# Attention and a quantised feed-forward block on one core: a ring of three PSUM banks, a new order of work, half of the normalisation on GpSimd

**Profile.** How to read it: one execution, slowest core, us unless ns; L and a number is a source line. 1 busy time by engine, 2 the same in 40 slices (tenths; PEclk the granted TensorE clock), 3 DMA queues, 4 the chain that set the end, 5 groups by cost and what they waited for, 6 DMA issues and landing times.

```text
span 1552.8 us, 18609 instructions
## 1 busy us (share of the span) xinstructions
PE 1478.1 (95%) x6774; PEld 722.5 (47%) x6774; DVE 794.3 (51%) x1143; ACT 658.0 (42%) x1189; POOL 217.5 (14%) x281
## 2 busy tenths in 40 slices
PE   7888788999999999999999999999999999999996
PEld 5555555544444444444444444444444444444442
DVE  4666666684464463463473463563463463563340
ACT  5676766424434433433433333433433333433344
POOL 1222222101101101101101101101101101101102
PEclk9899999999999999999999999999999999999999
DMA  5121212215755746746737737737737737737748
GB/s 173 61 72 68 75 62 68 64 46 96 148 96 106 146 86 118 144 75 129 142 66 137 139 61 148 136 58 148 134 64 149 131 60 149 135 56 149 144 84 163
DMA packets 44723, 166.42 MB, mean 107 GB/s; under 512 B 6416, under 2 KB 9232, under 8 KB 40336
## 3 DMA queue, kind: packets, MB, share of 16 engines
q0 software_dynamic: 25344, 92.29, 35.9%
q1 hardware_dynamic: 19200, 73.42, 17.0%
q10 hardware_dynamic: 144, 0.26, 0.1%
HBM read 65.28 MB, written 100.66 MB: 107 GB/s over the span
## 4 chain that ended last, share of the span: by engine, by line
PE 84%; DVE 8%; issue 5%; ACT 2%; POOL 0%; POOLq 0%; ACTq 0%; DVEq 0%
PE ps L470 45%; PE ps L526 25%; PE ps L413 2%; PE ps L381 2%; PE ps L631 2%; PE ps L409 2%; PE ps L414 2%; PE ps L616 2%; PE ps L403 1%; DVE w_gu L1101 1%; DVE xt L1025 1%; DVE h_all L1012 1%; DVE stats L1000 1%; PE ps L368 1%; ACT stage L790 1%
## 5 line engine op out<-in xcount | busy, mean ns | idle before, releaser
L470 PE MATMUL ps<-xt,w_gu 128*128 128x512 f16 x3528 | 789.2, 379 | 2.2 <-ACT temps L760 2.2
L470 PEld LDWEIGHTS ps<-xt,w_gu 128*128 128x128 f16 x3528 | 345.1, 98 | 417.3 <-ACT temps L760 3.0
L526 PE MATMUL ps<-w_d_all,h_all 128*128 128x512 f16 x1920 | 440.6, 379 | 5.6 <-ACT stage L790 5.6
L790 ACT ACTIVATE stage<-ps,pow 128x512 f32<-128x512 f32 x352 | 240.6, 687 | 407.2 <-PE ps L526 390.3
L343 POOL DMA_DIRECT2D out<-stage x176 | 152.4, 866 | 1097.1 <-ACT stage L790 1097.1
L526 PEld LDWEIGHTS ps<-w_d_all,h_all 128*128 128x128 f16 (+1 forms) x1920 | 187.1, 98 | 234.5 <-ACT stage L790 10.1
L1166 DVE TENSOR_TENSOR temps<-ps,temps 128x512 f32<-128x512 f32 x42 | 29.1, 692 | 236.0 <-PE ps L470 236.0
L777 ACT CAST h_all<-temps 128x512 f16<-128x512 f32 x42 | 25.8, 613 | 132.4 <-DVE temps L1185 132.4
L1171 DVE TENSOR_TENSOR temps<-ps,temps 128x512 f32<-128x512 f32 x42 | 29.1, 692 | 95.4 <-PE ps L470 95.4
L1175 DVE TENSOR_TENSOR temps<-ps,temps 128x512 f32<-128x512 f32 x42 | 29.0, 690 | 75.7 <-PE ps L470 75.7
L1179 DVE TENSOR_TENSOR temps<-ps,temps 128x512 f32<-128x512 f32 x42 | 28.9, 689 | 75.1 <-PE ps L470 75.1
(11 more groups left out here) (108 smaller groups left out, 1295.2 us busy)
## 6 DMA issues: line engine op xcount, KB each, us to landing
out<-stage POOLq DMA_DIRECT2D x176, 512.0 KB, 5.4
grid<-grids SPq DMA_DIRECT2D x136, 256.0 KB, 5.0
raw<-packed SPq DMA_DIRECT2D x22, 512.0 KB, 4.3
stage<-x SPq DMA_DIRECT2D x13, 512.0 KB, 3.6
out<-stage SPq DMA_DIRECT2D x13, 512.0 KB, 2.6
raw_d<-packed SPq DMA_DIRECT2D x12, 512.0 KB, 8.1
w_gu<-ctx SPq DMA_DIRECT2D x16, 128.0 KB, 2.1
w_gu<-x SPq DMA_DIRECT2D x3, 512.0 KB, 3.4
```

The costliest lines, as they stand in the source:

```text
L470: mm = pe.matmul(bank, w_gu[e][:, wp, w, P * j:P * j + P], xt[:, xb, xp, j, cols], start=(fresh and n == 0), stop=(n == 3 * J - 1), skip_g ...
L526: mm = pe.matmul(ps[:, 6 + oh, :], h, w, start=(n == 0), stop=(n == len(products) - 1))
L790: act.activation(stage[:, t % STAGES, NOUT * oh:NOUT * oh + NOUT], ps[:, 6 + oh, :], ACT.Copy, scale=pow2[:, 10:11]).then_inc(s_stage, 1)
```

**Old kernel.**

- time before, median of 3: 1557.01 us (1554.44 to 1559.08)
- the profiled execution's own time: 1554.79 us
- its span: 1552.8 us
- PE / DVE / ACT / POOL busy, share of the span: 95% / 51% / 42% / 14%
- ScalarE's normalisation (L682), 128 tiles of 128x256: 54.5 us busy, 499 ns each
- ScalarE's exponentials (L668), 128 tiles of 128x256: 58.9 us busy, 478 ns each
- the chain that ended last: PE 84%, DVE 8%, issue 5%, ACT 2%

**Task.**

```python
def xattn(pcd_up, pcd_down, Wq, Wk, Wv, Wskip):
    q = einsum('oc,bcn->bon', Wq, pcd_up)
    k = einsum('oc,bcm->bom', Wk, pcd_down)
    v = einsum('oc,bcm->bom', Wv, pcd_down)
    attention = softmax(einsum('bcn,bcm->bnm', q, k) / sqrt(C), axis=-1)
    return einsum('oc,bcn->bon', Wskip, pcd_up) + einsum('bnm,bcm->bcn', attention, v)

x = x + xattn(layernorm(x), ctx, Wq, Wk, Wv, Wskip)
h = layernorm(x)
x = x + (silu(h @ Wg.T) * (h @ Wu.T)) @ Wd.T      # inner size 2752
```

**Change tried.** The transposed probabilities, the keys and the blocks no longer have banks of their own: all go in turn through a ring of banks 4, 5 and 7 (`RING`), in the order in which TensorE uses them (`USES`), and each use waits for the reader of the use three before it. The transposed probabilities are copied bank by bank. The normalised input `xn` gets a third buffer, in `raw_d`. Each engine's work in a step is put in a new order, in which the transposes of batch i's first half end step i, and statistics of the input run one batch further ahead. The second half's probabilities are normalised by GpSimd; the first half's stay with ScalarE.

```diff
+def blocks_of_step(i, which):
+    k = i // 2
+    found = {
+        "sums": [(k - 2, T3), (k - 2, T4)] if i % 2 else [(k - 2, T1), (k - 2, T2)],
+        "between": [(k - 1, X21)] if i % 2 else [],
+        "after": [(k - 1, X22)] if i % 2 else [(k - 1, X11)],
+    }[which]
+    return [(q, u) for q, u in found if 0 <= q < B // 2]
+def uses_of_step(i):
+    uses = [("block", u) for w in ("sums", "between") for u in blocks_of_step(i, w)]
+    if i >= 1:
+        uses += [("probs", i - 1, 1, h) for h in range(2)]
+    uses += [("block", u) for u in blocks_of_step(i, "after")]
+    if i + 1 < B:
+        uses += [("keys", i + 1)]
+    if i < B:
+        uses += [("probs", i, 0, h) for h in range(2)]
+    return uses
+RING = [4, 5, 7]
+USES = [("keys", 0)] + [use for i in range(STEPS) for use in uses_of_step(i)]
...
-        xn = h_all[:, 0:2048].rearrange("p (s n) -> p s n", s=2)
+        xn = [h_all[:, 0:1024], h_all[:, 1024:2048], raw_d[:, :].bitcast(F32)]
...
@@ GpSimd
+            def normalize_probs(b):
+                pool.wait_ge(s_inv, 2 * b + 2)
+                for t in range(NTH):
+                    pr = prob[:, NTH + t, :]
+                    pn = pool.tensor_scalar(pr, pr, inv_total[:, 1, t:t + 1], None, ALU.mult)
+                pn.then_inc(s_prob1, 1)
...
             for i in range(1, STEPS):
-                k = (i - 1) // 2 - 1 if i % 2 else -1
+                k = (i - 3) // 2 if i % 2 else -1
                 if k >= 0:
                     blocks_of_x(k, T1)
                     blocks_of_x(k, T2)
-                if i + 1 < B:
-                    inverse_deviation(0, i + 1)
+                if i + 2 < B:
+                    inverse_deviation(0, i + 2)
                 if k >= 0:
                     blocks_of_x(k, T3)
                     blocks_of_x(k, T4)
+                if i < B:
+                    normalize_probs(i)
                 inverse_deviation(1, i - 1)
@@ TensorE
+            def bank_free(use):
+                n = NTH_USE[use] - len(RING)
+                if n < 0:
+                    return
+                kind, *of = USES[n]
+                if kind == "probs":
+                    b, f, h = of
+                    pe.wait_ge(s_prob_t_sb, 4 * b + 2 * f + h + 1)
+                elif kind == "keys":
+                    pe.wait_ge(s_vt_sb, of[0] + 1)
+                else:
+                    pe.wait_ge(s_xt_lo, NTH_UNIT[of[0]] + 1)
...
+            for i in range(STEPS):
+                if i < B:
                     energies(i, 0)
+                for unit in blocks_of_step(i, "sums"):
+                    block_transposed(unit)
+                if i >= 1:
                     values(i - 1, 0)
+                for unit in blocks_of_step(i, "between"):
+                    block_transposed(unit)
+                if i < B:
+                    energies(i, 1)
+                if i >= 1:
                     probs_transposed(i - 1, 1)
+                for unit in blocks_of_step(i, "after"):
+                    block_transposed(unit)
+                if i + 1 < B:
+                    keys_values(i + 1)
+                if i >= 1:
                     values(i - 1, 1)
+                if i < B:
+                    probs_transposed(i, 0)
@@ ScalarE
             def probs_out(b, f):
-                act.wait_ge(s_prob_t, 2 * b + f + 1)
-                act.copy(prob_t[:, f, :, :], ps_t).then_inc(s_prob_t_sb, 1)
+                for h in range(2):
+                    act.wait_ge(s_prob_t, 4 * b + 2 * f + h + 1)
+                    act.copy(prob_t[:, f, h, :], ring_bank(("probs", b, f, h))).then_inc(s_prob_t_sb, 1)
...
+            def step(i):
+                for unit in blocks_of_step(i, "sums"):
+                    block_hi(unit)
+                if i < B:
                     exponentials(i, 0)
+                    normalize_probs(i)
+                for unit in blocks_of_step(i, "between"):
+                    block_hi(unit)
+                if i >= 1:
                     probs_out(i - 1, 1)
+                if i % 2 == 0:
+                    for unit in blocks_of_step(i, "after"):
+                        block_hi(unit)
+                if i < B:
+                    exponentials(i, 1)
+                if i % 2 == 1:
+                    for unit in blocks_of_step(i, "after"):
+                        block_hi(unit)
+                if i + 1 < B:
                     keys_out(i + 1)
+                if i + 1 < B:
                     values_out(i + 1)
+                if i < B:
+                    probs_out(i, 0)
@@ VectorE
             def normalize(which, b):
                 dve.wait_ge(s_rstd[which], b + 1)
+                if which == 0 and b >= XNS:
+                    dve.wait_ge(s_att, 2 * (b - XNS) + 2)
...
             def step(i, meanwhile=None):
+                if i < B:
                     maxima(i, 0)
+                for unit in blocks_of_step(i, "sums"):
+                    block_lo(unit)
+                if i >= 2:
                     normalize(1, i - 2)
+                if i < B:
+                    inverse_total(i, 0)
+                if i >= 1:
                     add_attention(i - 1, 0)
+                if i + 2 < B:
+                    x_arrived(i + 2)
+                    row_stats(0, i + 2)
+                if i < B:
                     maxima(i, 1)
+                for unit in blocks_of_step(i, "between"):
+                    block_lo(unit)
+                if i % 2 == 0:
+                    for unit in blocks_of_step(i, "after"):
+                        block_lo(unit)
                 if meanwhile:
                     meanwhile()
+                if i < B:
+                    inverse_total(i, 1)
+                if i % 2 == 1:
+                    for unit in blocks_of_step(i, "after"):
+                        block_lo(unit)
+                if 1 <= i and i + 1 < B:
                     normalize(0, i + 1)
+                if i >= 1:
                     add_attention(i - 1, 1)
                     row_stats(1, i - 1)
```

More of the change, by code:

```diff
@@ L29 @@
 WARM_UP = 10
-EARLY = 1
 JW = 1024
@@ L49, in batch_of @@
     return 8 * (i // 8) + i % 8 // 2 + 4 * (i % 2)
-def units_of_step(i):
+def blocks_of_step(i, which):
     k = i // 2
[L55 to L58, removed]
+    found = {
[3 more added lines that the diff above has]
+    }[which]
     return [(q, u) for q, u in found if 0 <= q < B // 2]
@@ L63 @@
 LATE = [(6, T3), (6, T4), (7, X21), (7, X22), (7, T1), (7, T2), (7, T3), (7, T4)]
-UNITS = [u for i in range(STEPS) for u in units_of_step(i)] + LATE
+UNITS = [u for i in range(STEPS) for w in ("sums", "between", "after") for u in blocks_of_step(i, w)] + LATE
 NTH_UNIT = {u: n for n, u in enumerate(UNITS)}
-UNITS_BEFORE = [sum(len(units_of_step(j)) for j in range(i)) for i in range(STEPS + 1)]
+def uses_of_step(i):
[10 more added lines that the diff above has]
+USES = [("keys", 0)] + [use for i in range(STEPS) for use in uses_of_step(i)]
+NTH_USE = {use: n for n, use in enumerate(USES)}
+XNS = 3
 def build(nc, x, ctx_in, att_weights, packed, grids, scales, zeros, out):
@@ L128, in build, with ring_bank @@
         ps_e = [ps[:, 2 * f:2 * f + 2, :].rearrange("p b (t m) -> p (b t) m", m=M) for f in range(2)]
-        ps_t = ps[:, 4:6, :]
         ps_o = ps[:, 6, :]
         ps_m = ps[:, 7, :]
+        def ring_bank(use):
+            return ps[:, RING[NTH_USE[use] % 3], :] if use in NTH_USE else ps_m
         s_weights_in = sem("s_weights_in")
@@ L162, in build @@
         s_prob = sem("s_prob")
+        s_prob1 = sem("s_prob1")
         s_prob_t = sem("s_prob_t")
@@ L209, in wait @@
                 eng.wait_ge(s, count)
-        def stages(i):
-            return i < B, 1 <= i <= B, 2 <= i < B + 2, i + 1 < B
         @block.sync
@@ L268, in load_pair @@
                     load_grid(3 * p + 1, base_weight + 2)
+                if isinstance(p, int):
+                    sp.wait_ge(s_att, 2 * B)
                 load_raw_d(3 * p + 2, base_lo)
@@ L301, in inverse_deviation @@
                 par = b % 2
+                wait(pool, s_rstd[which], b)
                 pool.wait_ge(s_mv[which], b + 1)
@@ L322, in _ @@
             inverse_deviation(0, 1)
+            inverse_deviation(0, 2)
+            normalize_probs(0)
+            pool.wait_ge(s_extreme, 1)
+            pool.partition_all_reduce(pow2_tmp[:, 0:6], pow2[:, 0:6], P,
+                                      bass.bass_isa.ReduceOp.max).then_inc(s_extreme_all, 1)
             for i in range(1, STEPS):
-                k = (i - 1) // 2 - 1 if i % 2 else -1
+                k = (i - 3) // 2 if i % 2 else -1
                 if k >= 0:
@@ L351, in _, with keys_values @@
         def _(pe):
-            def keys_values(b, before):
+            def bank_free(use):
[10 more added lines that the diff above has]
+                    pe.wait_ge(s_xt_lo, NTH_UNIT[of[0]] + 1)
+            def keys_values(b):
                 par = b % 2
+                bank = ring_bank(("keys", b))
```

(182 more changed lines are left out.)

**Effect.** The kernel now needs 3.3% less time.

| | before | after |
|---|---|---|
| median | 1558.05 us (1554.44 to 1560.29) | 1506.74 us (1504.64 to 1508.69) |
| ratio, 95% interval | | 0.9673 [0.9649, 0.9696] |
| profiled span | 1552.8 us | 1504.4 us |
| start of the feed-forward part | 286.71 us | 239.45 us |
| from there to the end | 1266.1 us | 1265.0 us |

The kernel is 3.3% faster, and nearly all of it comes from the attention stage: 47.3 us of the 48.4 us between the two spans.

The account below looks back on a forecast made before the run. The prediction took hand-overs in a fixed order, clearest at the single bank, to set the attention step: 2.3 us a step over 16 steps is 37 us, 1557 - 37 = 1520 us, range 1500 to 1547 us.

Parts of the forecast that it names:

- that term: Attention stage: TensorE waits for VectorE's subtraction from the single bank for blocks, keys and values; 2.3 us a step, 37 us.
- part of the busy time was at half clock: TensorE in attention: some of its busy time ran at half clock, so its floor isn't hard; no size given.
- the next floor: Attention steps: TensorE's own busy time, 14.1 us a step, bounds the step once the waits are gone.
- The 1504 us named for a TensorE at its floor: Whole kernel, if TensorE reached its busy time everywhere in attention: 53 us saved, 1504 us.
- The third buffer of normalised rows: Attention: ends VectorE's wait before writing normalised rows, 1.8 us a step; overlaps the bank waits, so not added.
- Taking one group of normalisations a step off ScalarE: Attention: ScalarE gives up one 1.70 us group a step and pays some 0.2 us for split copies.
- GpSimd's tile: Attention: GpSimd normalises four 128x256 tiles a step at an estimated 0.65 us each, 2.6 us a step.
- the half step of slack: Attention: the new order lets half a step pass before TensorE needs the tiles GpSimd normalises.
- the way to the other side: Attention: late GpSimd normalisation delays transposes, waiting blocks hold TensorE up; 1 us net lost a step, 1573 us; slower 0.07.

**Why the prediction was right, and where its sizes were off.**

1. **The main cause: one PSUM bank held keys, values and blocks, and TensorE stood still until VectorE had subtracted from it.** The prediction named it, and it held. With the ring of three banks alone, in the old order, with two buffers and ScalarE normalising everything, the kernel took 1505.8 us, against 1554.3 us of the kernel before beside it; the whole change took 1506.74 us. With everything but the ring it took 1570.8 us. Handing over the probabilities bank by bank, without sharing banks, gave nothing (ratio 1.0021).
2. **The size of that term was the step that missed.** The prediction priced these waits at 2.3 us a step, 37 us in all; the medians moved by 51.3 us, the attention stage of the trace by 47.3 us. In ten steady steps it was 4.1 us a step: 2.7 us less idle time and 1.4 us less busy time. Two things were left out of the sum. The waits ahead of the keys' matmuls, 7.8 us between 100 and 300 us, stood in the trace under "issue" and not under VectorE, though the code waits for the same bank; with them it is 32.9 us in 10.7 steps, 3.1 us a step. And TensorE ran part of its work at the lower clock: 0.91 to 0.95 granted before, 1.00 after, with the same 128 matmuls in 28.2 or 29.9 us before and in 26.0 us after. The prediction said that part of the busy time was at half clock, but gave it no price. The ring is what brought the clock back: with the ring alone it is 1.00 in every pair of steady steps, and in the same kernel with fixed banks, where the waits are, 0.87 to 0.95. Over the 16 steps the gain is less than 16 x 4.1 us: these ten steps give 41 of the 47.3 us. The first steps have few blocks or none and hardly waited before, and in its first 30 us the kernel after has gaps of 3.8 and 5.3 us that the one before has not.
3. **TensorE's busy time of 14.1 us a step was named as the next floor, and it was none.** It held stretches at the lower clock, as the prediction itself remarked when it said that this bound isn't hard. The same work took 13.0 us a step at full clock, and the whole step 13.6 us. The 1504 us named for a TensorE at its floor was nearly reached, but not for that reason: by a step below that floor and a slower start.
4. **The third buffer of normalised rows was said to free VectorE and was not counted in the sum.** Leaving it out of the sum was right. VectorE's wait before writing these rows fell from 16.5 us (between 100 and 230 us) to none in the whole change and to 8.8 us with the ring alone, which has two buffers, and both have pairs of steps of 27.1 us. The third buffer wasn't taken out of the whole change by itself.
5. **Taking one group of normalisations a step off ScalarE was noted and not priced; by itself it gives nothing.** With only that part the kernel took 1559.7 us (ratio 1.0022). Inside the new order it is needed: with the whole change but ScalarE normalising both halves, the time was 1523.3 us. So this part pays back what the new order costs, at least with that normalisation at the one place that was tried, and the old order with the ring needs neither.
6. **GpSimd's tile was estimated at 0.65 us and took 1.02 us on average**, 4.1 us a step instead of 2.6. It had the room (16.65 us busy in two steps of 27.11), and the half step of slack held: TensorE waited for it once, 2.4 us, in the third step.
7. **Of the way to the other side one half was real, but hidden by the ring.** The prediction feared that a late normalisation on GpSimd and blocks at the new places would hold TensorE up. The first hardly happened (point 6). The second did, without the ring: the new order alone took 1588.9 us, with 52.2 us of waits for the block subtraction between 100 and 300 us. With three banks in turn 6.6 us of them are left in the whole change, and 12.8 us where ScalarE normalises both halves.

**What to carry to other kernels.**

When an in-order engine waits for the reader of its last result, let all short-lived results share the free banks in turn, in the order in which they are made, before changing orders or moving work between engines: here that alone gave 3.1% and the rest gave nothing more. Add up such waits by the buffer that the code waits for, "issue" lines included. Take TensorE's floor from a stretch at full clock: some of the 2 us waits here were followed by matmuls at half clock, and one more such stretch made a pair of steps 1.7 us longer.

**What the runs showed of the hardware.**

GpSimd's `tensor_scalar` with a scalar for each partition took 1021 ns on average for 128x256 f32 (median 919 ns), where ScalarE does the same tile in 499 ns. The group of GpSimd from the page of the kernel after:

```profile
L336 POOL TENSOR_SCALAR temps<-temps,inv_total 128x256 f32<-128x256 f32 x64 | 64.4, 1021 | 32.2 <-DVE inv_total L1054 32.1
```

And that of ScalarE from the page of the kernel before:

```profile
L682 ACT ACTIVATE temps<-temps,inv_total 128x256 f32<-128x256 f32 x128 | 54.5, 499 | 10.9 <-DVE inv_total L1034 10.9
```

VectorE and GpSimd slowed each other where these instructions met. The timeline of the kernel after, where VectorE's subtractions for the weights meet GpSimd's block subtractions:

```profile
172.69 1.04 POOL L349 TENSOR_TENSOR w_d_all<-h_all 128x512 f32<-128x512 f32 x1
173.14 1.13 DVE L1116 TENSOR_TENSOR w_gu<-quant,w_gu 128x512 f16<-128x512 f32 x1
...
173.69 1.75 POOL L349 TENSOR_TENSOR w_d_all<-h_all,w_d_all 128x512 f32<-128x512 f32 x1
174.20 2.32 DVE L1116 TENSOR_TENSOR w_gu<-raw,w_gu 128x1024 f16<-128x1024 f32 x1
```

The same two VectorE instructions in the timeline of the kernel before, with GpSimd idle:

```profile
203.89 0.68 DVE L1101 TENSOR_TENSOR w_gu<-quant,w_gu 128x512 f16<-128x512 f32 x1
204.49 1.22 DVE L1101 TENSOR_TENSOR w_gu<-raw,w_gu 128x1024 f16<-128x1024 f32 x1
```

0.68 us become 1.13 us, and 1.22 us become 2.32 us. GpSimd's own subtraction goes from 1.30 us (L319 before, at 231.61 us; 12 of them average 1301 ns) to 1.75 us. The Trainium skill, "SBUF — State Buffer", section "Who interferes with whom", says that a `tensor_tensor` of VectorE with both inputs in SBUF contends with GpSimd's reads. The trace agrees, by 1.55 us for this pair. It shows in no step: with the ring alone, in the old order, a pair of steps takes the same 27.1 us.
